# Two load queues, a bias row spread by a matmul, fillers before the values, and high parts first, in a post-norm transformer block

## The edit

Four things are changed in the start of the program. ScalarE issues the loads of x's first piece, the value weights and the bias row on its own queue, and SyncE keeps the others. The value bias comes as one row of 256 numbers; a matmul with ones spreads it to 128 partitions in PSUM, and VectorE copies it to SBUF. Three more products of ones stand on TensorE behind it, ahead of the bias products. The values and G products take their high x high terms first and wait for the low parts only when they come to them; ScalarE and VectorE do their splits in another order.

```diff
-        wv_in = sb("wv_in", [P, DC * D + DV])
+        v_bias, bv_row = sb("v_bias", [P, DV]), sb("bv_row", [1, D])
@@ SyncE
-            load_piece(0)
-            sp.dma_start(wv_in[:, 0:DC * D + D], w_v).then_inc(wv_loaded, 16)
-            load_piece(1)
-            load_piece(2)
+            for n in range(1, len(PIECES)):
+                sp.dma_start(xt_raw(n), xt_piece(n)).then_inc(xt_loaded[n], 16)
@@ TensorE, setup(), behind the M products
+            def keep_busy(count):
+                for n in range(count):
+                    products(psum[:, 7, 0:P], [(ones[:], ones[:])])
...
+                pe.wait_ge(bv_loaded, 16)
+                products(ps_bv, [(ones[0:1, :], bv_row[:])]).then_inc(bv_psum, 1)
+                keep_busy(UNTIL_VALUES)
@@ values(j)
-                pe.wait_ge(xt_lo_set, pieces_for((j + 1) * P))
+                pe.wait_ge(xt_hi_set, pieces_for((j + 1) * P))
                 if j == 0:
-                    pe.wait_ge(wv_lo_set, 1)
-                    pe.wait_ge(wb_lo_set, 1)
+                    pe.wait_ge(wv_hi_set, 1)
+                    pe.wait_ge(wb_hi_set, 1)
+                elif j == 2:
+                    pe.wait_ge(bv_set, 1)
...
-                products(ps_v[j], [t for k in range(DC) for t in split_terms(
-                    xt_hi[:, k, rows_j], xt_lo[:, k, rows_j], wv_hi[:, k, :], wv_lo[:, k, :])]).then_inc(v_psum, 1)
+                products(ps_v[j], [(xt_hi[:, k, rows_j], wv_hi[:, k, :]) for k in range(DC)], stop=False)
+                pe.wait_ge(xt_lo_set, pieces_for((j + 1) * P))
+                products(ps_v[j], [(xt_lo[:, k, rows_j], wv_hi[:, k, :]) for k in range(DC)], start=False, stop=False)
+                if j == 0:
+                    pe.wait_ge(wv_lo_set, 1)
+                    pe.wait_ge(wb_lo_set, 1)
+                products(ps_v[j], [(xt_hi[:, k, rows_j], wv_lo[:, k, :]) for k in range(DC)],
+                         start=False).then_inc(v_psum, 1)
@@ g_unit(u)
-                pe.wait_ge(xt_lo_set, pieces_for((half + 1) * HALF))
+                pe.wait_ge(xt_hi_set, pieces_for((half + 1) * HALF))
...
-                    products(ps_g[u], [(m_hi[:, k, m_c], part[:, k, columns]) for part in (xt_lo, xt_hi)],
-                             start=k == 0, stop=False)
+                    nc.tensor.matmul(ps_g[u], m_hi[:, k, m_c], xt_hi[:, k, columns], start=k == 0, stop=False)
...
+                pe.wait_ge(xt_lo_set, pieces_for((half + 1) * HALF))
+                products(ps_g[u], [(m_hi[:, k, m_c], xt_lo[:, k, columns]) for k in range(DC)],
+                         start=False).then_inc(g_psum, 1)
@@ ScalarE, setup()
+                act.dma_start(xt_raw(0), xt_piece(0)).then_inc(xt_loaded[0], 16)
+                act.dma_start(wv_raw[:], w_v).then_inc(wv_loaded, 16)
+                act.dma_start(bv_row[:], v_row).then_inc(bv_loaded, 16)
                 xt_high(0)
                 act.wait_ge(wv_loaded, 16)
                 nc.scalar.activation(wv_hi...)
-                xt_high(1)
                 act.wait_ge(wb_lo_set, 1)
                 (the two m_hi activations)
+                xt_high(1)
                 xt_high(2)
@@ VectorE, setup(): xt_low(0) and wv_lo move behind the two splits of the bias columns,
@@ xt_low(1) behind the m_lo splits, and between them
+                dve.wait_ge(bv_psum, 1)
+                nc.vector.tensor_copy(v_bias[:, 0:D], ps_bv).then_inc(bv_set, 1)
@@ constants
+UNTIL_VALUES = 3
```

More of the change, by code:

```diff
@@ L19, with postln_block_kernel @@
 W1, W2 = 0, 1
-def postln_block_kernel(nc, x, x_t, w_qk, w_v, cols, w1_t, w2_t, out):
+def postln_block_kernel(nc, x, x_t, w_qk, w_v, v_row, cols, w1_t, w2_t, out):
     S, D = x.shape
@@ L54, in postln_block_kernel @@
         b1_col, identity, b2_row = column[:, 0:FC], column[:, FC:FC + P], column[:, FC + P:]
-        wv_in = sb("wv_in", [P, DC * D + DV])
-        wv_raw, v_bias = wv_in[:, 0:DC * D].rearrange("p (c d) -> p c d", c=DC), wv_in[:, DC * D:]
+        v_bias, bv_row = sb("v_bias", [P, DV]), sb("bv_row", [1, D])
         bqk = sb("bqk", [P, DC])
@@ L100, in postln_block_kernel @@
             wqk = sb_early("wqk", [P, DC, 2 * D + 2])
+            wv_raw = sb_early("wv_raw", [P, DC, D])
             tern_raw = sb_early("tern_raw", [P, 2, D * FF // P])
@@ L126, in postln_block_kernel @@
         ps_g = [psum[:, bank, :] for bank in (4, 5, 7, 6)]
+        ps_bv = psum[:, 3, 0:D]
         ps_dot = psum[:, 2, 2 * DC:2 * DC + 2]
@@ L141, in postln_block_kernel @@
         wqk_loaded = [sem(f"wqk_loaded{f}") for f in range(DC)]
-        wv_loaded, cols_loaded = sem("wv_loaded"), sem("cols_loaded")
+        wv_loaded, bv_loaded, cols_loaded = sem("wv_loaded"), sem("bv_loaded"), sem("cols_loaded")
+        bv_psum, bv_set = sem("bv_psum"), sem("bv_set")
         xt_loaded = [sem(f"xt_loaded{n}") for n in range(len(PIECES))]
@@ L170, in postln_block_kernel, with xt_piece @@
         out_view = out.rearrange("(p i) d -> p i d", p=P)
+        def xt_piece(n):
+            a, b = PIECES[n]
+            return x_t[P * DC * a:P * DC * b].rearrange("(p c n) -> p c n", p=P, c=DC)
         def norms_by_act(count):
@@ L219, in split_terms @@
                 return [(l_lo, r_hi), (l_hi, r_lo), (l_hi, r_hi)]
+            def keep_busy(count):
+                for n in range(count):
+                    products(psum[:, 7, 0:P], [(ones[:], ones[:])])
             def setup():
                 pe.wait_ge(const_set, 1)
-                for n in range(WARM_UP):
-                    products(psum[:, 7, 0:P], [(ones[:], ones[:])])
+                keep_busy(WARM_UP)
                 for f in range(DC):
@@ L278, in g_unit @@
                         pe.wait_ge(m_lo_set, k + 1)
-                    last = nc.tensor.matmul(ps_g[u], m_lo[:, k, m_c], xt_hi[:, k, columns], start=False,
-                                            stop=k == DC - 1)
-                last.then_inc(g_psum, 1)
+                    nc.tensor.matmul(ps_g[u], m_lo[:, k, m_c], xt_hi[:, k, columns], start=False, stop=False)
+                pe.wait_ge(xt_lo_set, pieces_for((half + 1) * HALF))
+                products(ps_g[u], [(m_hi[:, k, m_c], xt_lo[:, k, columns]) for k in range(DC)],
+                         start=False).then_inc(g_psum, 1)
             def scores(j):
@@ L428, in setup @@
             def setup():
+                act.dma_start(xt_raw(0), xt_piece(0)).then_inc(xt_loaded[0], 16)
+                act.dma_start(wv_raw[:], w_v).then_inc(wv_loaded, 16)
+                act.dma_start(bv_row[:], v_row).then_inc(bv_loaded, 16)
                 xt_high(0)
                 act.wait_ge(wv_loaded, 16)
-                nc.scalar.activation(wv_hi[:, :, 0:D], wv_raw, ACT.Copy).then_inc(wv_hi_set, 1)
-                xt_high(1)
+                nc.scalar.activation(wv_hi[:, :, 0:D], wv_raw[:], ACT.Copy).then_inc(wv_hi_set, 1)
                 act.wait_ge(wb_lo_set, 1)
@@ L575, in setup @@
                 nc.vector.tensor_reduce(dot_sum[:, 0:1], bqk[:], AX_X, ALU.add).then_inc(bqk_set, 1)
[L576 to L579, removed]
                 dve.wait_ge(m_psum, 1)
@@ L584, in setup @@
                                                wv_hi[:, :, D:DV].bitcast(F32), ALU.mult, ALU.subtract).then_inc(wb_lo_set, 1)
-                xt_low(1)
+                xt_low(0)
+                dve.wait_ge(bv_psum, 1)
+                nc.vector.tensor_copy(v_bias[:, 0:D], ps_bv).then_inc(bv_set, 1)
+                dve.wait_ge(wv_hi_set, 1)
+                nc.vector.tensor_tensor(wv_lo[:, :, 0:D], wv_raw[:], wv_hi[:, :, 0:D].bitcast(F32),
+                                        ALU.subtract).then_inc(wv_lo_set, 1)
                 for k in range(DC):
@@ L589, in setup @@
                                                    ALU.mult, ALU.subtract).then_inc(m_lo_set, 1)
+                xt_low(1)
                 dve.wait_ge(bias_psum, 1)
@@ L597, in take_values @@
                 if j == 0:
-                    dve.wait_ge(wv_loaded, 16)
+                    dve.wait_ge(bv_set, 1)
                     dve.wait_ge(const_set, CONSTS)
@@ L601, in take_values @@
                 dve.wait_ge(v_psum, j + 1)
-                nc.vector.tensor_tensor(v_f[:, j, :], ps_v[j], v_bias, ALU.add).then_inc(v_taken, 1)
+                nc.vector.tensor_tensor(v_f[:, j, :], ps_v[j], v_bias[:], ALU.add).then_inc(v_taken, 1)
             def g_low(u):
@@ L848 @@
 PIECES = [(0, 256), (256, 512), (512, 1024)]
-_INS = ["x", "x_t", "w_qk", "w_v", "cols", "w1_t", "w2_t"]
+_INS = ["x", "x_t", "w_qk", "w_v", "v_row", "cols", "w1_t", "w2_t"]
 def kernel(L0_attn_x, L0_attn_W, L0_attn_b, L0_ffn_W1, L0_ffn_b1, L0_ffn_W2, L0_ffn_b2):
@@ L871 @@
         "w_qk": np.concatenate([W[:D], b[:D, None], b[D:2 * D, None], W[D:2 * D]], axis=1).reshape(DC, P, -1),
-        "w_v": np.concatenate([chunks(W[2 * D:].T, DC).reshape(P, -1), np.broadcast_to(b[2 * D:], (P, D))], axis=1),
+        "w_v": chunks(W[2 * D:].T, DC),
+        "v_row": b[2 * D:].reshape(1, D),
```

## The computation

```python
qkv = einsum('bsd,fd->bsf', x, W) + b            # x: (8, 1024, 256), D = 256
q, k, v = split(qkv, 3, axis=-1)
attn = softmax(einsum('bik,bjk->bij', q, k) / D, axis=1)   # over the queries i
x = layernorm(x + einsum('bij,bjk->bik', attn, v))
t(w) = clip(round(w / mean|w|), -1, 1)
h = gelu(einsum('bsd,fd->bsf', x, t(W1)) + b1)   # 1024 wide
out = layernorm(x + einsum('bsf,df->bsd', h, t(W2)) + b2)
```

## Where the time went without the edit

| | us |
|---|---|
| median of 3 runs | 110.19 (110.17 to 110.78) |
| the profiled execution's own time | 110.61 |
| its span on the slowest core (core 2) | 108.8 |
| spans of the other cores | 106.8 to 107.9 |
| mean granted TensorE clock: core 2; core 7; the others | 0.969; 0.968; 0.978 to 0.984 |
| TensorE busy, share of the span | 98.7, 91% |
| VectorE; ScalarE; GpSimd busy | 79.4; 60.0; 37.2 |

### Profiler output for the unedited kernel

How to read it: one execution, slowest core, us unless ns; L and a number is a source line. 1 busy time by engine, 2 the same in 40 slices (tenths; PEclk the granted TensorE clock), 3 DMA queues, 4 the chain that set the end, 5 groups by cost and what they waited for, 6 DMA issues and landing times.

```text
span 108.8 us, 1588 instructions; the slowest of 8 cores (106.8 to 108.8 us)
## 1 busy us (share of the span) xinstructions
PE 98.7 (91%) x538; PEld 85.9 (79%) x538; DVE 79.4 (73%) x167; ACT 60.0 (55%) x101; POOL 37.2 (34%) x80
## 2 busy tenths in 40 slices
PE   6991999999999999999949999999999999999910
PEld 6781978788888888888838889888888989899900
DVE  0007554468799999999799968696998785886751
ACT  4017406959999399867930426125899628832000
POOL 0000000001552243334660953597085082415350
PEclk9998559999999999999999999999999999999999
DMA  3999998500000000000000000000000000201022
GB/s 81 213 244 369 295 316 214 221 0 6 0 0 3 0 0 0 3 6 0 0 0 0 3 0 0 6 0 0 0 0 0 0 0 6 96 3 68 29 96 96
DMA packets 2312, 6.46 MB, mean 59 GB/s; under 512 B 256, under 2 KB 640, under 8 KB 2048
## 3 DMA queue, kind: packets, MB, share of 16 engines
q1 hardware_dynamic: 2304, 6.36, 19.4%
HBM read 5.31 MB, written 1.05 MB: 58 GB/s over the span
## 4 chain that ended last, share of the span: by engine, by line
PE 53%; DVE 20%; ACT 10%; DMA 6%; POOL 3%; issue 3%; SPq 1%; POOLq 1%; ACTq 0%; DVEq 0%
PE psum L214 36%; PE psum L334 8%; DVE s_max L633 6%; DMA wv_in<-in_w_v 6%; ACT p_f L462 4%; PE psum L333 4%; DVE p_lo L650 4%; DVE s_bias L641 3%; DVE g_lo L608 2%; ACT p_hi L467 2%; POOL v_hl L799 2%; PE psum L356 2%; POOL v_scaled L795 1%; PE psum L279 1%; ACT g_hi L455 1%
## 5 line engine op out<-in xcount | busy, mean ns | idle before, releaser
L334 PE MATMUL psum<-v_hl,p_hi 128*128 128x512 f32 x56 | 20.1, 397 | 0.0
L795 POOL TENSOR_TENSOR v_scaled<-v_f,p_rsum 128x256 f32<-128x256 f32 x8 | 6.9, 860 | 30.2 <-DVE p_rsum L646 29.9
L333 PE MATMUL psum<-v_hl,p_lo 128*128 128x256 f32 x56 | 15.8, 283 | 1.5 <-POOL v_hl L799 1.5
L477 ACT ACTIVATE x<-x,shift,rstd 128x256 f32<-128x256 f32 x10 | 6.0, 600 | 18.3 <-POOL shift L813 18.3
L214 PE MATMUL psum<-xt_hi,g_lo 128*128 128x512 f32 x32 | 12.8, 399 | 0.2 <-DVE g_lo L608 0.2
L214 PE MATMUL psum<-xt_lo,g_hi 128*128 128x512 f32 x32 | 12.5, 390 | 0.0
L214 PE MATMUL psum<-xt_hi,g_hi 128*128 128x512 f32 x32 | 12.5, 390 | 0.0
L333 PEld LDWEIGHTS psum<-v_hl,p_lo 128*128 128x128 f32 x56 | 10.6, 189 | 2.1 <-issue 1.7
L334 PEld LDWEIGHTS psum<-v_hl,p_hi 128*128 128x128 f32 x56 | 10.5, 188 | 2.1
L462 ACT ACTIVATE p_f<-psum,s_bias 128x1024 f32<-128x1024 f32 x8 | 8.9, 1114 | 5.2 <-DVE s_bias L641 5.2
L494 ACT ACTIVATE p_f<-psum,column 128x512 f32<-128x512 f32 x16 | 10.6, 688 | 1.4 <-PE psum L214 1.4
(11 more groups left out here) (94 smaller groups left out, 242.5 us busy)
## 6 DMA issues: line engine op xcount, KB each, us to landing
tern_raw<-in_w_t SPq DMA_DIRECT2D x2, 1024.0 KB, 11.7
x<-in_x SPq DMA_DIRECT2D x2, 512.0 KB, 15.5
out<-x SPq DMA_DIRECT2D x3, 256.0 KB, 2.4
wqk<-in_w_qk SPq DMA_DIRECT2D x2, 257.0 KB, 3.6
p_f<-in_x_t SPq DMA_DIRECT2D x2, 256.0 KB, 6.6
p_f<-in_x_t SPq DMA_DIRECT2D x1, 512.0 KB, 7.7
wv_in<-in_w_v SPq DMA_DIRECT2D x1, 384.0 KB, 6.7
out<-x SPq DMA_DIRECT2D x2, 128.0 KB, 1.9
```

What stands on the lines that cost most here:

```text
L333: nc.tensor.matmul(*low, start=False, stop=False)
L334: last = nc.tensor.matmul(*high, start=False, stop=j == TILES - 1)
L795: nc.gpsimd.tensor_tensor(v_scaled[:], v_f[:, j, 0:D], p_rsum[:, j:j + 1].broadcast_to([P, D]), ALU.mult).then_inc(v_scaled_set, 1)
```

## A guess before measuring

Up to the first scores, only TensorE's own order and the loads were taken to set the time. Values later 0.2, late weights 0.6, clock kept -2.9 sum to -2.1 us, carried to the end: 108.0 us, range 106.3 to 109.7.

## On the chip

Run time went up by 3.6%.

The changed kernel took 114.53 us (median of four, 113.73 to 114.75) against 110.48 us for the kernel before in the same comparison: a ratio of 1.036, interval 1.029 to 1.044, so slower by 3.6%. The forecast was 108.0 us.

The account below looks back on a forecast made before the run.

Parts of the forecast that it names:

- The second half of the query and key weights lands later; I charge 0.6 us: Loads ahead of M: two queues share bandwidth, so the second half of these weights lands later, costing 0.6 us.
- If the pause is gone the clock stays: Value and first G products: without the 2.3 us wait TensorE keeps full clock, and 5.7 us shrink to about 2.9.
- the sum: Up to the first scores: 0.2 + 0.6 - 2.9 = -2.1 us, expected to carry through to the end.
- The change fills the pause: TensorE behind M: bias row 0.9 us, fillers 1.5, bias and dot products 1.2; values reached at about 10.8 us.
- The rival named: Ahead of M: shared loads delay M by 2 us, the clock falls; about 111.5 us; slower by over 1%: 0.08.
- the forecast's 6.7 us at half speed: Whole span of core 2 before the change: mean clock 0.969 read as about 6.7 us at half speed, costing 3.4.

## Looking back

### Why the prediction was wrong

**The main cause.** The second load queue made the query and key weights late; TensorE then paused ahead of M (the matrix made from those weights, in two halves) and between its halves; and on six of eight cores its clock stayed at or fell to half until 17 to 20 us, through M, the added work, the values and most of the first G products. The kernel went from 110.5 to 114.5 us. With those pauses filled by products of ones, and the weights as late as ever, it took 110.23 us and no core of the profiled execution was longer than 108.2 us, where the changed kernel on the same chip took 115.06 us and the kernel before 110.52.

**"The second half of the query and key weights lands later; I charge 0.6 us": the size failed.** The second half had landed at 4.3 to 5.2 us before; in the changed kernel it landed at about 6.8 to 8.7 us, 3.3 us later on the slowest core than on the slowest one before. With the loads put back on one queue it landed at 4.4 to 5.6 us. The bytes to be moved were known: 514 KB of weights had stood alone at the head of one queue, and now 512 KB stood beside them in another. Between 1 and 5.2 us the DMA engines of a core moved 151 to 202 GB/s before and 156 to 225 GB/s in the changed kernel. So two queues gave little more bandwidth but mainly another order, and it was the first need, the weights, that lost. The Trainium skill ("DMA: Bandwidth & Descriptors", section "Queues, rings and completion order") says the same: SyncE's and ScalarE's queues run on the same 16 engines, and each engine takes turns between the queues that it has work for. The traces agree, by the landing times above. Sharing may not be all of it: on the three cores where the weights landed last (0, 3, 7) nothing moved before 2 us, and 55 to 183 GB/s between 2 and 3 us, where every core had 228 to 288 GB/s in that stretch before the change. Why those loads start late is open.

**"If the pause is gone the clock stays": right where it could be seen, but only one pause was looked at.** The forecast filled the pause of 2.3 us between the bias products and the values, and put the new ones ahead of it at nothing: 1.4 and 1.0 us on the slowest core, by the weights, and with them 4.6 us of half clock. On the two cores that came out of them at full clock, the sum was nearly right: M ended at 7.9 and 7.8 us (7.9 forecast), no wait was left ahead of the values, the first scores began 3.0 us earlier than on the slowest core before (16.41 against 19.43 us on core 2; 2.1 us forecast), and the spans were 105.8 and 105.6 us. With the loads put back on one queue five cores kept their clock and ended at 105.3 to 105.6 us. The time is that of the slowest of eight cores, though, and a gain on two of them is worth nothing. The Trainium skill ("TensorE: Matmul & The Clock Gate", section "What's actually happening") puts it as "the default state is throttled, and activity releases the throttle". The traces agree in that all cores start at half rate (twelve passes of the opening products take 2.93 us, six later ones at full clock 0.94), and before the change all of them reached full rate by the end of M, just where the pauses now lie.

**"The change fills the pause", with a bias row of 0.9 us and fillers of 1.5 us: at half clock they were pure length.** They took 1.22 + 1.65 us on the slowest core (0.69 + 0.94 us at full clock, on core 2), directly behind a late M. The last input of the first value products was ready at 10.74 us there, and the values began at 15.06. Without bias row and fillers, queues and order kept, the kernel took 111.68 us against 115.06 with them. The two queues alone, in the kernel before, cost only 1.1% (112.43 against 111.08 us). So the loads bring the half clock, and the added work turns 1.1% into 3.6 to 3.9%.

**The sum, put right by rows** (beginning of the first scores, slowest core before 19.43 us): -3.0 us for full clock and no wait (core 2 of the changed kernel), +2.5 us for an M that ends at 10.5 instead of 7.9 us (18.96 with pauses filled, against 16.41; part of it the fillers' own length), +4.6 us for half clock (23.58 against 18.96): +4.1 us, and 4.15 were measured. The forecast's -2.1 us, its 0.6 us for late weights included, stands against the first term; of the other two it had nothing.

**The rival named was nearly the right one.** "The shared loads hold the M products back by 2 us and the clock falls anyway, in the new gap ahead of them" was forecast at 111.5 us, with at most the 8% given to any slower outcome. What happened is that M ended 3.2 us later on the slowest core, and the clock fell in the gap between the halves on three cores and never rose on three others. The rival was too cheap, by the added work at half rate, and the chance should have come from one row: M's passes began 0.1 us behind the opening products on the slowest core. There was no slack ahead of the first half, and any delay of its load would open a pause.

**What stays open.** Which core loses the clock isn't settled by the length of a pause. In the changed kernel core 1 paused only 0.24 and 0.61 us and stayed at half rate until 17 us, while core 6 paused 0.18 and 1.14 us and was at full rate in the second half of M. In a repeat of the changed kernel one core paused 1.98 us ahead of M, reached full rate during M and ended at 107.4 us; another paused 0.65 us and ran at half rate up to the first G products (110.4 us). With both pauses filled, no core was longer than 108.6 us in ten executions.

### What to carry to other kernels

A second DMA queue added little bandwidth here; it took it from whatever was first (the weights, which landed 3.3 us later on the slowest core), so find out who waits for that first. Before fillers are put into one idle stretch of TensorE, list all of them up to there, those that the change itself opens among them, because filler behind a pause that has already cost the clock was only more work at half rate here, 2.9 us of it. And where the time is that of the slowest of eight cores, look at all eight: a change that helps two cores and hurts six has lost.

### What the runs showed of the hardware

A core whose TensorE had never left half clock was recorded with a granted clock of 1.00: four M passes took 2.09 us on core 3 of the changed kernel under a mean of 0.998, and 1.14 us on core 2, also 0.998. The clock has to be read from the durations of equal matmuls, at the start of a program above all. The Trainium skill ("TensorE: Matmul & The Clock Gate", section "Seeing it yourself") warns that these records can't be trusted on their own, and this trace agrees. It goes for the kernel before too: its slowest core is recorded at 1.00 up to 8.2 us, though its twelve opening passes took 2.93 us, so the forecast's 6.7 us at half speed, taken from the mean clock, leaves the opening out. On the six slow cores of the changed kernel the mean tells only which of them had once left half rate: 0.947 to 0.949 on the three that fell back, 0.995 to 0.998 on the three that had not risen.

Being busy again didn't bring the clock back soon. On core 0 of the changed kernel TensorE was busy without a pause from 8.21 us on and still showed 0.50 through 16.3 us. In these 8.1 us it ran the rest of M, a product with one row of weights, three fillers, products two columns wide, and the values.
